# Residual sums taken in halves ahead of two small attentions, and the last groups' copies dealt out alternately

**Trace summary.** One profiled execution on the slowest core, in us unless ns is written; L12 is line 12 of the kernel. 1 busy time (PEld: TensorE's weight loads), 2 busy tenths in 40 slices (PEclk: granted clock), 3 DMA queues, 4 the chain that ended last, 5 costly groups with the idle time before them and its releaser, 6 DMA issues.

```text
span 413.5 us, 8844 instructions; the slowest of 8 cores (412.0 to 413.5 us)
## 1 busy us (share of the span) xinstructions
PE 400.8 (97%) x3282; PEld 345.7 (84%) x3282; DVE 259.1 (63%) x571; ACT 235.8 (57%) x569; POOL 83.8 (20%) x142
## 2 busy tenths in 40 slices
PE   8899999999998999999999999999999999999997
PEld 7778999999997889998989988987866988666595
DVE  3657676575677565665756665574595675697532
ACT  4565574564576355555554654673586765698510
POOL 1703342331334031331413232000100400000000
PEclk9999999999999999999999999999999999999999
DMA  7989998353362253344243235289760399800000
GB/s 188 219 270 245 232 319 308 128 193 121 143 224 112 104 174 128 137 151 150 78 154 127 101 104 204 59 281 288 266 205 3 125 305 279 278 2 4 0 2 24
DMA packets 15402, 66.52 MB, mean 161 GB/s; under 512 B 1736, under 2 KB 2824, under 8 KB 9088
## 3 DMA queue, kind: packets, MB, share of 16 engines
q1 hardware_dynamic: 10914, 57.98, 43.8%
q10 hardware_dynamic: 4446, 7.97, 6.4%
HBM read 65.72 MB, written 0.23 MB: 159 GB/s over the span
## 4 chain that ended last, share of the span: by engine, by line
PE 87%; DVE 4%; DMA 3%; ACT 3%; issue 1%; POOL 0%; ACTq 0%; DVEq 0%
PE bank_proj L255 11%; PE bank_proj L257 11%; PE bank_proj L256 11%; PE bank_proj L662 6%; PE bank_o L694 5%; PE bank_x L255 4%; PE bank_o L264 4%; PE bank_s L264 4%; PE bank_x L256 4%; PE bank_x L257 4%; PE bank_t L679 2%; PE bank_o L844 2%; PE bank_s L820 2%; DMA raw<-in_ctxT 2%; PE bank_proj L803 2%; PE bank_t L820 2%
## 5 line engine op out<-in xcount | busy, mean ns | idle before, releaser
L1267 DVE TENSOR_TENSOR piece_low<-raw,piece_high 128x512 fp32r<-128x512 f32 x100 | 71.5, 738 | 10.9 <-ACT piece_high L995 10.8
L1670 POOL TENSOR_SCALAR p<-p,rinv 112x376 f32<-112x376 f32 x32 | 39.2, 1226 | 162.3 <-DVE rinv L1367 162.3
L995 ACT CAST piece_high<-raw 128x512 fp32r<-128x512 f32 x100 | 59.5, 619 | 6.0 <-DMA raw<-in_block 3.7
L255 PE MATMUL bank_proj<-ctxT_high,piece_high 128*128 128x376 f32 (+1 forms) x144 | 48.8, 339 | 0.7 <-DVE ctxT_low L1373 0.4
L256 PE MATMUL bank_proj<-ctxT_low,piece_high 128*128 128x376 f32 (+1 forms) x144 | 48.3, 335 | 0.0
L257 PE MATMUL bank_proj<-ctxT_high,piece_low 128*128 128x376 f32 (+1 forms) x144 | 48.2, 335 | 0.0
L255 PE MATMUL bank_proj<-vblock_high,ctxT_high 128*126 128x512 f32 x108 | 43.3, 401 | 1.4 <-DVE vblock_low L1267 1.2
L257 PE MATMUL bank_proj<-vblock_high,ctxT_low 128*126 128x512 f32 x108 | 42.6, 395 | 0.0
L256 PE MATMUL bank_proj<-vblock_low,ctxT_high 128*126 128x512 f32 x108 | 42.5, 393 | 0.0
L1033 ACT ACTIVATE kT_high<-bank_proj,cols 128x375 fp32r<-128x375 f32 x32 | 18.3, 572 | 40.3 <-PE bank_proj L257 40.3
L1267 DVE TENSOR_TENSOR vblock_low<-raw,vblock_high 128x512 fp32r<-128x512 f32 x38 | 31.4, 831 | 12.6 <-ACT vblock_high L995 12.6
(11 more groups left out here) (258 smaller groups left out, 860.9 us busy)
## 6 DMA issues: line engine op xcount, KB each, us to landing
raw<-in_block SPq DMA_DIRECT2D x32, 1024.0 KB, 6.8
qraw<-in_qw ACTq DMA_DIRECT2D x29, 256.0 KB, 3.7
raw<-in_m0up SPq DMA_DIRECT2D x4, 1024.0 KB, 6.1
raw<-in_m1up SPq DMA_DIRECT2D x4, 1024.0 KB, 8.0
raw<-in_block SPq DMA_DIRECT2D x8, 256.0 KB, 4.4
row<-in_rows SPq DMA_DIRECT2D x8, 224.0 KB, 11.6
raw<-in_l1q SPq DMA_DIRECT2D x1, 1024.0 KB, 10.1
raw<-in_l1kl SPq DMA_DIRECT2D x1, 1024.0 KB, 7.0
```

The costliest lines, as they stand in the source:

```text
L255: pe.matmul(out, sh, mh, start=first, stop=False)
L995: nc.scalar.copy(split_piece(u)[0], raw_piece(u)).then_inc(w_high, 1)
L1267: nc.vector.tensor_tensor(low, raw_piece(u), high, ALU.subtract).then_inc(w_split, 1)
L1670: nc.gpsimd.tensor_scalar(p[:, n % 2, 0:SKB], p[:, n % 2, 0:SKB], rinv[:, n % 2:n % 2 + 1], None, ALU.mult).then_inc(p_normed, 1)
```

**Timings so far.**

- median of 3 runs: 416.54 us (416.22 to 416.64)
- profiled execution's own time: 415.38 us
- its span, slowest core: 413.5 us (cores 412.0 to 413.5)
- TensorE busy: 400.8 us (97%)
- VectorE busy: 259.1 us (63%)
- ScalarE busy: 235.8 us (57%)
- granted TensorE clock: 1.000 on every core

**Reference program.**

```python
x = L0(x, ctx)      # two attentions of 16 heads of 128, then an MLP (gelu); each adds a residual
# L1: 16 heads of 32, keys are the context and the latents themselves
h = concat(ctx, x); q = x @ q_w + q_b; k, v = split(h @ kv_w + kv_b)
a = softmax(where(mask, q k^T / 32, -inf)) @ v
x = x + mlp(rmsnorm(a @ out_w + out_b + x))
# L2: 32 query heads of 16, 8 key heads
a = softmax(q k^T / 4 + mask) @ v
x = layernorm(a @ Wo + bo + x)
# L3: one head of 512; x = x + alpha * softmax(q k^T / sqrt(512)) v w_o^T
```

**Modification.** Ahead of both small attentions the residual sum is done in two halves of 256 columns (`add_halves`); TensorE turns blocks 0 and 1 after the first half and blocks 2 and 3 after the second, and ScalarE copies after the first two turns. The first latent product waits for ScalarE's copies before its features 0 and 1, and for VectorE's before 2 and 3. Two pairs of filler products in front of the first attention go. The twelve value products are placed 3, 1, 2, 3, 3 (the last six inside the second attention's first steps) where they were 4, 4, 1, 3, and VectorE copies their sum after the maxima of group 1 instead of before them. In the last group of either attention VectorE copies turned weights 0 and 2 and ScalarE 1 and 3, and VectorE makes the scales, and scales the output of the chunk before, between its two copies.

```diff
@@ -214,7 +214,15 @@
                 self.turns.append(("R", self.ends(k - 2)))
             if 0 <= k - 1 < groups:
                 self.turns += [("T", HG * (k - 1) + r) for r in range(HG)]
-        self.by_act = [what == "R" or n % HG < HG // 2 for what, n in self.turns]
+        self.by_act = [what == "R" or n in self.act_turns(n // HG) for what, n in self.turns]
+
+    def act_turns(self, group):
+
+        heads = range(HG * group, HG * (group + 1))
+        return heads[1::2] if group == self.groups - 1 else heads[:HG // 2]
+
+    def dve_turns(self, group):
+        return [n for n in range(HG * group, HG * (group + 1)) if n not in self.act_turns(group)]
 
     def ends(self, group):
 
@@ -378,6 +386,7 @@
                                                 "recip", "spread_made", "t_done", "r_done", "turn_act", "turn_dve",
                                                 "pv_done", "feat_done")}
 
+        x_half, turned_first = sem("x_half"), sem("turned_first")
         turned_half, q3_done, q3_out, t3_done, t3_high, t3_split = (
             sem(n) for n in ("turned_half", "q3_done", "q3_out", "t3_done", "t3_high", "t3_split"))
         s3_done, n3_done, e3_done, r3_done, scale3 = (
@@ -565,10 +574,14 @@
 
             @block.tensor
             def _(pe):
-                def turn(n, src):
+                def turn(n, src, halves_ready=None):
 
                     for i in range(C):
+                        if halves_ready is not None and i % 2 == 0:
+                            pe.wait_ge(*halves_ready[i // 2])
                         mm = pe.transpose(turn_bank(i), src[:, i * P:(i + 1) * P], ident[0:SQ, 0:SQ])
+                        if halves_ready is not None and i == 1:
+                            mm.then_inc(turned_first, 1)
                     mm.then_inc(turned, 1)
 
                 def features_ready(n):
@@ -762,10 +775,7 @@
 
 
                 busy(2, sbank[0])
-                pe.wait_ge(x_new, 3)
-                turn(3, x)
-                busy(2, sbank[0])
-                features_ready(3)
+                turn(3, x, ((x_half, 1), (x_new, 3)))
                 tokens = lambda i: slice(i * SQ, (i + 1) * SQ)
                 band = lambda r: slice(32 * r, 32 * (r + 1))
 
@@ -778,6 +788,8 @@
                     name = {"1Q": "l1q", "1KL": "l1kl", "2Q": "l2q"}[l + what]
                     loaded(pe, name)
                     for k in range(C):
+                        if e == 0 and k % 2 == 0:
+                            pe.wait_ge(turn_dve if k else turn_act, {"1": 4, "2": 6}[l])
                         mm = by_columns(pe, to[:, 0:SQ], plain(name, k, i * P, P), feature(k), k == 0, k == C - 1)
                     mm.then_inc(s["lat_done"], 1)
 
@@ -832,8 +844,8 @@
                     s, at = small[a.layer], a.chunk(i)
                     if i == 0:
                         pe.wait_ge(s["lat_out"], len(LAT[a.layer]))
-                    pe.wait_ge(s["turn_act"], a.count(("T", HG * i + 1)))
-                    pe.wait_ge(s["turn_dve"], a.count(("T", HG * i + 3)))
+                    pe.wait_ge(s["turn_act"], a.count(("T", a.act_turns(i)[-1])))
+                    pe.wait_ge(s["turn_dve"], a.count(("T", a.dve_turns(i)[-1])))
                     if i % a.per == 0 and at:
                         pe.wait_ge(s["feat_done"], at)
                     elif a.layer == "2" and i == 0:
@@ -915,22 +927,20 @@
                 mlp(1, turn_values)
 
 
-                values3(0, range(0, 4))
-                pe.wait_ge(x_new, 5)
-                turn(5, x)
-                values3(0, range(4, 8))
-                features_ready(5)
+                values3(0, range(0, 3))
+                turn(5, x, ((x_half, 2), (x_new, 5)))
+                values3(0, range(3, 4))
                 keys2 = lambda i, rows: k2_at(rows, i % 2)
                 latent("2", "Q", 0)
                 latent("2", "Q", 1)
-                values3(0, range(8, 9))
+                values3(0, range(4, 6))
                 pe.wait_ge(k2_split, 2)
                 unit_out(pe, "L2V")
                 scores(SMALL["2"], 0, keys2)
                 latent("2", "Q", 2)
                 latent("2", "Q", 3)
-                values3(0, range(9, VALUE_STEPS))
-                attend(SMALL["2"], keys2, lambda i, t, r: v2[:, i % 2, t, band(r)], "l2o")
+                attend(SMALL["2"], keys2, lambda i, t, r: v2[:, i % 2, t, band(r)], "l2o",
+                       lambda: values3(0, range(6, 9)), lambda: values3(0, range(9, VALUE_STEPS)))
 
 
                 values3(1, range(VALUE_STEPS))
@@ -1010,9 +1020,11 @@
                     act.wait_ge(ln_mean, n + 1)
                     nc.scalar.activation(dev[:, :], mv[:, 1:2], ACT.Sqrt, bias=tok(eps)).then_inc(ln_dev, 1)
 
-                def turn_out(n, scale=None, bias=None):
-
-                    act.wait_ge(turned, n + 1)
+                def turn_out(n, scale=None, bias=None, first=None):
+                    if first is None:
+                        act.wait_ge(turned, n + 1)
+                    else:
+                        act.wait_ge(turned_first, first)
                     for i in range(2):
                         kw = {}
                         if scale is not None:
@@ -1138,7 +1150,7 @@
                 prepare(ACT.Exp)
 
 
-                turn_out(3)
+                turn_out(3, first=1)
                 act.wait_ge(turn_act, 4)
                 act.wait_ge(turn_dve, 4)
                 nc.scalar.copy(fs.high[:, :, :], featT[:, :, :]).then_inc(fs_high, 1)
@@ -1178,12 +1190,13 @@
                     for k in range(1, a.groups + 2):
                         if a.ends(k - 2) is not None:
                             scales_out(a, a.ends(k - 2))
-                        if k - 1 < a.groups:
-                            weights_out(a, HG * (k - 1))
+                        mine = a.act_turns(k - 1) if k - 1 < a.groups else ()
+                        for n in mine[:1]:
+                            weights_out(a, n)
                         if k < a.groups:
                             weights(a, HG * k)
-                        if k - 1 < a.groups:
-                            weights_out(a, HG * (k - 1) + 1)
+                        for n in mine[1:]:
+                            weights_out(a, n)
                         if k < a.groups:
                             for r in range(1, HG):
                                 weights(a, HG * k + r)
@@ -1217,7 +1230,7 @@
                 prepare(ACT.Exp)
 
 
-                turn_out(5)
+                turn_out(5, first=2)
                 latent_high("2", "Q", 0)
                 latent_high("2", "Q", 1)
                 for r in range(HG):
@@ -1300,6 +1313,13 @@
                             step = nc.vector.tensor_copy(featT[:, i, :], src)
                     step.then_inc(turn_dve, 1)
 
+                def add_halves(n):
+
+                    dve.wait_ge(residual, n + 1)
+                    for h in range(2):
+                        nc.vector.tensor_tensor(x[:, side(h)], xr[:, side(h)], xbank[0:SQ, side(h)], ALU.add
+                                                ).then_inc(x_new if h else x_half, 1)
+
                 def add_residual(n, to):
 
                     dve.wait_ge(residual, n + 1)
@@ -1423,7 +1443,7 @@
                 dve.wait_ge(down_done, NF * QH)
 
 
-                add_residual(2, x)
+                add_halves(2)
                 turn_out(3)
                 dve.wait_ge(fs_high, 1)
                 dve.wait_ge(turn_dve, 4)
@@ -1487,6 +1507,15 @@
 
                 def attend(a, mask, scale, between, first=lambda: None):
                     for k in range(1, a.groups + 2):
+                        if k == a.groups:
+
+                            first_turn, second_turn = a.dve_turns(k - 1)
+                            weights_out(a, first_turn)
+                            scales_made(a, a.ends(k - 1))
+                            if a.ends(k - 2) is not None:
+                                chunk_out(a, a.ends(k - 2))
+                            weights_out(a, second_turn)
+                            continue
                         for r in range(HG):
                             if r == 2 and a.ends(k - 1) is not None:
                                 scales_made(a, a.ends(k - 1))
@@ -1542,7 +1571,7 @@
                 dve.wait_ge(down_done, 2 * NF * QH)
 
 
-                add_residual(4, x)
+                add_halves(4)
                 turn_out(5)
                 latent_low("2", "Q", 0)
                 latent_low("2", "Q", 1)
@@ -1550,9 +1579,11 @@
                     maximum(SMALL["2"], r, mask2[:, :], 1.0)
                 for i in range(2, C):
                     latent_low("2", "Q", i)
-                dve.wait_ge(v3_done, 1)
-                nc.vector.tensor_copy(v3[:, 0, :], v3_banks[0][0:KW, :]).then_inc(v3_out, 1)
-                attend(SMALL["2"], mask2[:, :], 1.0, [])
+                def first_values():
+                    dve.wait_ge(v3_done, 1)
```

(3 more changed lines are left out.)

**Predicted.** TensorE was taken to set the pace up to the small attentions, waiting at each entry, and ScalarE inside the second. Terms 0.5 + 0.9 + 0.3 + 0.1 = 1.8 us off 416.54 gave 414.7 us, range 413.9 to 415.7.

**Outcome.** The kernel needs nearly the same time, 0.41% less.

The changed kernel takes 414.69 us (median of 8 runs), the kernel before, run beside it, 416.59 us; the ratio is 0.9959, 95% interval 0.9945 to 0.9973, so 1.1 to 2.3 us faster. Each median of 8 includes one slow execution (431.47 us, with a granted clock of 0.926 on two cores, and 467.78 us for the kernel before), which the ratio leaves out. The profiled execution took 414.68 us.

The account below looks back on a forecast made before the run.

Parts of the forecast that it names:

- The first entry, 0.5 us forecast from halving the sum: Ahead of the first small attention: transposes start 0.27 us earlier, copy waits for two, latent needs two copies; 0.5 us.
- The second entry to the latent, 0.9 us forecast: Ahead of the second small attention: halved sum, value products moved except one, latent near 351.8; 0.9 us earlier.
- 0.9 us kept: Second small attention: ScalarE sets the pace, moved products fill TensorE's idle time, so the entry's 0.9 us stays.
- The last group of the first attention, 0.3 us forecast: End of first small attention: last weigh, behind VectorE's scaled output, starts once TensorE is free, 0.3 us sooner.
- The last group of the second attention, 0.1 us forecast: End of second small attention: the last copy bounds it less than in the first; 0.1 us.
- That a gain at the first attention is carried to the second: Between the small attentions: TensorE is busy without a gap, so the gain is carried; no separate size.
- The way to a loss that the forecast held strongest: Second attention: value products and copy delay VectorE's weight copies, losing 0.9 us plus about 1 us; 417.0 us, first entry hidden.

Follow-up runs that it names:

- the four other kernels: Changed kernel with whole sums, old value-product places, old last groups, or value-sum copy cut to 64 columns: ratios 0.9996, 0.9979, 0.9983, 0.9969 to the kernel before.

**Why the prediction was right on the time and wrong in two of its terms.**

The main cause is that TensorE waits less at the entries of the two small attentions, because the residual sum comes in halves, the first latent product starts on ScalarE's half of the copies, and at the second entry fewer value products stand in the way: from the residual sum's start to the first latent product 2.01 us became 1.48 at the first entry, and to the first scores 4.47 us became 3.83 at the second. With both sums whole again the first entry took 1.94 us and the second 4.29 us, and the ratio to the kernel before was 0.9996 (0.9974 to 1.0018) instead of 0.9959 (0.9945 to 0.9973); by the stages 0.92 us of the gain was lost. The forecast was 414.7 us (413.9 to 415.7) and the time 414.69 us, but the terms add up differently: forecast 1.8 us, traced to stages 1.29 us.

- **The first entry, 0.5 us forecast from halving the sum: right.** 0.53 us, of which 0.07 us stayed with both sums whole. The half sum took 0.42 us as estimated from the durations of 512 and 112 columns, the first turn started 0.27 us sooner, and the first copy waited for two turns of x instead of four and started 0.46 us sooner. That the latent begins on the first two copies matters as much: VectorE's copies still ended 0.2 us after it began, and from that an estimated 0.3 us would be lost with one wait for all copies; no run shows that by itself. Halving costs VectorE little: 0.75 us for the pair, 0.69 us for the whole. The Trainium skill, page "VectorE: DVE Perf Modes", section "Two Vector instructions with no wait between them", says that an instruction starts only after all earlier ones when it is held, which these two are not by its rule. The trace agrees: one of 0.42 us and one of 0.41 took 0.75 us together.
- **The second entry to the latent, 0.9 us forecast from the halving and from three value products fewer in the way: right.** 0.87 us, from 2.36 to 1.49. It takes both parts: the halving and its separate waits without the moved products brought it to 2.16 us, the moved products with a whole sum to 1.95; to the first scores the four times are 4.47, 4.27, 4.29 and 3.83 us. With the sum in halves and the products in their old places the features were copied 0.37 us before TensorE got to the latent (351.16 and 351.53); with the products moved and the whole sum TensorE was free and waited for the features.
- **"0.9 us kept" up to the end of the second attention: wrong, the step that failed.** 0.51 us was kept. The sum left out that two value products, and not one, now stand between the latents and the first scores, 0.23 us. And it took VectorE's copy of the value sum, moved from before the maxima of group 1 to after them, for free: the attention grew from 33.86 to 33.99 us. With products and copy in their old places it took 33.85 us. The six products moved into the attention did fit in TensorE's idle time there, as forecast: with them in place and only the copy cut from 0.69 to 0.22 us the attention took 33.87 us, against 33.86 before the change.
- **The last group of the first attention, 0.3 us forecast because the last weighted sum waited for VectorE's scaled output: right, a little large.** 0.25 us; with the old dealing and the old place of that output put back together the stage went from 25.93 to 26.18 us, all of it, and the weighted sum waited for the scaled output again. Which of the two matters wasn't taken apart.
- **The last group of the second attention, 0.1 us forecast because the last copy bounds it less: wrong.** Nothing: 33.99 us with the new dealing and with the old. From TensorE's output products to the weighted sum it was 1.05 us in the kernel before and after, all of it TensorE's own order; in the first attention that stretch was 1.30 us and became 1.05.
- **That a gain at the first attention is carried to the second, as TensorE is busy between them: right.** The stretch from the first attention's residual sum to the second entry took 30.17 us and 30.16 us.
- **The way to a loss that the forecast held strongest** was the copy inside the second attention holding back VectorE's work. It is real, and costs 0.13 us, not the whole 0.9 us and 1 us more.

That the time came out at the forecast is therefore partly chance: 0.5 us of the 1.8 wasn't in the stages. The ratio's interval covers 1.1 to 2.3 us and holds both figures, and the four other kernels measured 0.1 to 0.3 us less gain than their stages sum to, not more. The widest scatter in these traces lies ahead of the program's first residual sum, near 135 us: the cores of one execution reach it up to 1.5 us apart in the kernel before and the changed one, and up to 2.7 us in another run. From there to the first entry all six traces take 153.32 to 153.33 us. What makes the scatter is open.

**What to carry to other kernels.**

Where an engine's wait ends on a chain and its own queued work ends close behind, shortening one of them alone gains little, and the two alone less than both together: here 0.20 and 0.41 us up to the latent product, and 0.87 us together. Cut the chain in halves across engines so that the next engine starts on the first half, let it wait for each half by itself, and then take as much filler out of the way as the chain has become shorter; put the filler, and also the copy that follows from it, where each engine idles, not only TensorE. A reordering of copies pays only where the last wait of that group ends on what is reordered, and not on TensorE's own order: the same dealing was worth 0.25 us in one attention and 0.00 us in the other.

**What the runs showed that was not expected.**

With the whole sum, ScalarE and VectorE wait for the same four turns before they copy. At the first entry they start 0.07 us apart (1.38 and 1.45 us after the sum's start), at the second 0.43 us apart (1.38 and 1.81), on all eight cores of the kernel before, and just as far on all eight with both sums whole and the value products moved. In the changed kernel VectorE starts at 1.25 us at both entries. Nothing in the trace holds VectorE at the second entry in those 0.43 us; it begins as ScalarE's two copies end, but at the first entry the two overlap. The cause is open. In the kernel before, the latent started right after these late copies (352.64 and 352.73), so part of the second entry's gain is probably that they are no longer waited for. With the sum in halves and the products in their old places the latent followed the last product by 0.33 us instead of 0.47, which puts that part at 0.14 us, an estimate. With both sums whole and the products moved the delay cost nothing that the trace shows, since the latent starts on ScalarE's half.
